# The 128-point transform of the FFN moved from the hidden activations to the down weights

**Trace summary.** How to read it: one execution, slowest core, us unless ns; L and a number is a source line. 1 busy time by engine, 2 the same in 40 slices (tenths; PEclk the granted TensorE clock), 3 DMA queues, 4 the chain that set the end, 5 groups by cost and what they waited for, 6 DMA issues and landing times. The chain is left out here.

```text
span 294.5 us, 4710 instructions
## 1 busy us (share of the span) xinstructions
PE 273.1 (93%) x1813; PEld 237.4 (81%) x1816; DVE 238.0 (81%) x441; ACT 147.0 (50%) x238; POOL 10.0 (3%) x30
## 2 busy tenths in 40 slices
PE   8789399979999999999999999977999999999993
PEld 3445265869999999999999989766899989999862
DVE  1969998897996999899898856799668895878683
ACT  2898750106655664555655433322147773673630
POOL 0200000020000000000000005000000000000000
PEclk9999959999999999999999999999999999999998
DMA  6950499916171755546300085094000000000003
GB/s 234 419 213 19 146 364 434 425 76 212 49 277 26 298 164 189 221 146 240 115 0 3 0 323 249 16 378 178 0 2 0 0 3 0 2 1 2 0 0 71
DMA packets 6567, 40.47 MB, mean 137 GB/s; under 512 B 1169, under 2 KB 1425, under 8 KB 5266
## 3 DMA queue, kind: packets, MB, share of 16 engines
q1 hardware_dynamic: 6546, 40.18, 36.4%
HBM read 39.13 MB, written 0.52 MB: 135 GB/s over the span
## 5 line engine op out<-in xcount | busy, mean ns | idle before, releaser
L876 PE MATMUL bank<-s_xt_hi,s_gu_hi 128*128 128x256 f32 x120 | 34.0, 283 | 0.0
L877 PE MATMUL bank<-s_xt_lo,s_gu_hi 128*128 128x256 f32 x120 | 33.9, 283 | 0.0
L878 PE MATMUL bank<-s_xt_hi,s_gu_lo 128*128 128x256 f32 x120 | 33.9, 282 | 0.0
L994 PE MATMUL bank<-s_xf_hi,s_f_lo 128*128 128x256 f32 x128 | 31.1, 281 | 0.0
L994 PE MATMUL bank<-s_xf_hi,s_f_hi 128*128 128x256 f32 x128 | 31.1, 281 | 0.0
L459 ACT CAST s_xt_hi<-bank 128x512 fp32r<-128x512 f32 x10 | 5.9, 587 | 40.6 <-PE bank L668 34.9
L1515 DVE TENSOR_TENSOR s_f_lo<-s_ffn_raw,s_f_hi 128x1024 fp32r<-128x1024 f32 x16 | 19.6, 1225 | 6.1 <-ACT s_f_hi L592 6.1
L994 PEld LDWEIGHTS bank<-s_xf_hi,s_f_hi 128*128 128x128 f32 x128 | 24.1, 188 | 0.4
L994 PEld LDWEIGHTS bank<-s_xf_hi,s_f_lo 128*128 128x128 f32 x128 | 24.1, 188 | 0.3
L877 PEld LDWEIGHTS bank<-s_xt_lo,s_gu_hi 128*128 128x128 f32 x120 | 23.0, 191 | 0.2
L876 PEld LDWEIGHTS bank<-s_xt_hi,s_gu_hi 128*128 128x128 f32 x120 | 23.0, 191 | 0.3
(11 more groups left out here) (253 smaller groups left out, 713.1 us busy)
## 6 DMA issues: line engine op xcount, KB each, us to landing
s_moe_raw<-moe_gu SPq DMA_DIRECT2D x16, 768.0 KB, 5.9
s_ffn_raw<-ffn_w SPq DMA_DIRECT2D x4, 2048.0 KB, 9.8
s_moe_raw<-moe_dn SPq DMA_DIRECT2D x8, 768.0 KB, 4.4
s_big_raw<-att_w SPq DMA_DIRECT2D x4, 1024.0 KB, 8.7
s_big_raw<-down_w SPq DMA_DIRECT2D x1, 4096.0 KB, 25.2
s_l_raw<-l_w SPq DMA_DIRECT2D x1, 2560.0 KB, 15.2
out<-s_h SPq DMA_DIRECT2D x4, 128.0 KB, 2.3
s_tok_w<-tok_w SPq DMA_DIRECT2D x1, 256.0 KB, 2.7
```

What stands on the lines that cost most here:

```text
L876: pe.matmul(dst, w_hi, xt_hi[:, k, :], start=(k == 0), stop=False)
L877: pe.matmul(dst, w_hi, xt_lo[:, k, :], start=False, stop=False)
L878: last = pe.matmul(dst, w_lo, xt_hi[:, k, :], start=False, stop=(k == KC - 1))
L994: pe.matmul(tb(j, n)[:, 0:TOK], M[w][j][:, k, n * P:(n + 1) * P], M["xf_hi"][:, k, :], start=(w == "w_hi" and k == 0), stop=False)
```

**Old kernel.**

- median of 3 runs (all): 296.05 us (294.83, 296.05, 296.13)
- profiled execution, its own time: 296.34 us
- its span: 294.5 us
- busy, TensorE / VectorE / ScalarE: 273.1 / 238.0 / 147.0 us
- TensorE busy, 178 to 214 us (second attention): 31.57 of 36.00 us
- TensorE busy, 280 to 294.5 us (the end): 9.24 of 14.50 us
- 12 `keep_warm` ahead of the expert stage begin: at 57.62 us
- expert stage's first product begins: at 67.09 us
- TensorE's granted clock over the profiled run: 0.984 of full

**Task.**

```python
h = h + attn1(layernorm(h))            # second attention, 16 heads, 4 key heads
x = fwht(layernorm(h) * SU_ug) / 64    # over 512
g = x @ W_gate.T * (Wscale_ug[I:] * 64)
u = x @ W_up.T * (Wscale_ug[:I] * 64)  # I = 2048
x = fwht((silu(g) * u) * SU_dp) / 64   # over 2048 = 16 chunks of 128
h = h + x @ W_down.T * (Wscale_dp * 64)
```

**Patch.** The 128-point transform is taken off the hidden values (`rotate`, the split of `h` and the copy `hd_copied` go; `within_pairs` reads `h` itself) and put on the down weights. `turn(i)` multiplies chunk `TURNS[i]` of the raw down weights (128 x 512, fp32) by the Hadamard matrix into a bank, and `turned_back(i)` copies it back on ScalarE. Four of the 16 turns stand in the first attention's waits, ahead of the first fold; four ahead of the second attention, four inside it and four behind it, each in the place of `keep_warm` products. The last fold piece waits for all of them. The down weights are now loaded ahead of the second attention's weights. The diff, with the context cut down:

```diff
@@ -170,14 +170,17 @@
         fwh_ready, fw_ready, fg_done, fu_done = sem("fwh_ready"), sem("fw_ready"), sem("fg_done"), sem("fu_done")
-        fsilu, fglu, fh_hi, fh_ready = sem("fsilu"), sem("fglu"), sem("fh_hi"), sem("fh_ready")
-        hd_done, hd_copied, hd_read = sem("hd_done"), sem("hd_copied"), sem("hd_read")
+        fsilu, fglu = sem("fsilu"), sem("fglu")
+        turn_done, turned, hd_read = sem("turn_done"), sem("turned"), sem("hd_read")
         u_raw, u_hi, u_ready, wdh_ready, wd_ready, down_done = sem("u_raw"), sem("u_hi"), sem("u_ready"), sem("wdh_ready"), sem("wd_ready"), sem("down_done")
...
         XT_BANK = (1, 2, 1, 2, 1)
+        TURNS = (0, 4, 8, 12, 1, 5, 9, 13, 2, 6, 3, 7, 10, 14, 11, 15)
+        TURN_BANK = (7, 3, 7, 7, 7, 6, 2, 7, 1, 1, 5, 1, 0, 4, 0, 4)
+        TURNS_FIRST = 4
@@ -241,10 +244,7 @@
             M["silu"] = [sb(f"fs{j}", [P, TOK], F32, s) for j in range(2)]
-            M["h"] = [sb(f"fh{j}", [P, TOK], F32, s) for j in range(2)]
-            M["h_hi"] = [sb(f"fhh{j}", [P, TOK], F32R, s) for j in range(4)]
-            M["h_lo"] = [sb(f"fhl{j}", [P, TOK], F32R, s) for j in range(4)]
-            M["a"] = sb("fa", [P, 2, TOK], F32, s)
+            M["h"] = [sb(f"fh{j}", [P, 4, TOK], F32, s) for j in range(2)]
             M["u"] = sb("u", [P, 4, TOK], F32, s)
@@ -366,9 +366,9 @@
             sp.dma_start(wsdp[:], ws_dp.to_broadcast([P, C])).then_inc(ld_small, 16)
-            sp.dma_start(l1_raw[:], l1_w).then_inc(ld_l1, 16)
             sp.wait_ge(side_done, 8)
             sp.dma_start(big_raw[:], down_w).then_inc(ld_down, 16)
+            sp.dma_start(l1_raw[:], l1_w).then_inc(ld_l1, 16)
             for p in range(2, PAIRS):
@@ -458,6 +458,11 @@
                          ).then_inc(xt_hi_ready, 1)
+
+            def turned_back(i):
+
+                act.wait_ge(turn_done, i + 1)
+                act.copy(down_raw[:, TURNS[i], :], bank[TURN_BANK[i]][:]).then_inc(turned, 1)
@@ -530,7 +535,10 @@
+            for i in range(3):
+                turned_back(i)
             xt_high(2)
+            turned_back(3)
             xt_high(3)
@@ -580,7 +588,11 @@
+            turned_back(4)
+            turned_back(5)
             xt_high(4)
+            turned_back(6)
+            turned_back(7)
             xt_high(5)
@@ -605,15 +617,22 @@
             q_out(1)
+            turned_back(8)
             f_high(1)
...
             exp(3, L["sc"][:, 2, 1, 0:4], L["sc"][:, 3, 1, 0:4])
+            turned_back(9)
+            turned_back(10)
+            turned_back(11)
             act.activation(spare1[:], neg_half[:], ACT.Silu)
...
             xt_high(8)
+            for i in range(12, 15):
+                turned_back(i)
             xt_high(9)
+            turned_back(15)
             for n in range(2):
@@ -621,7 +640,7 @@
                 if c == 0:
-                    act.wait_ge(fold_done, 1)
+                    act.wait_ge(fold_done, 2)
                 if c >= 4:
@@ -642,17 +661,8 @@
                     u_high(f // 4 - 1)
-                act.wait_ge(fglu, f + 1)
-                if f >= 4:
-                    act.wait_ge(hd_done, f - 3)
-                act.copy(M["h_hi"][f % 4][:], M["h"][j][:]).then_inc(fh_hi, 1)
                 for c in wd_of(f):
                     wd_high(c)
-                if f % 4 == 3:
-                    act.wait_ge(hd_done, f)
-                    if f >= 4:
-                        act.wait_ge(hd_read, f // 4)
-                    act.copy(M["a"][:], tb(0, 3)[:].rearrange("p (i n) -> p i n", i=2)).then_inc(hd_copied, 1)
             wd_high(FC - 5)
@@ -706,6 +716,18 @@
                     pe.matmul(spare_bank[:, 0:TOK], ones_b[:, 0:P], ones_b[:, 0:TOK], start=True, stop=True)
+
+            def turn(i):
+
+                if i == 0:
+                    pe.wait_ge(ld_down, 16)
+                if i == TURNS_FIRST:
+                    pe.wait_ge(fold_done, 1)
+                earlier = [k for k in range(i) if TURN_BANK[k] == TURN_BANK[i]]
+                if earlier:
+                    pe.wait_ge(turned, earlier[-1] + 1)
+                pe.matmul(bank[TURN_BANK[i]][:], con[:, K_H:K_H + P], down_raw[:, TURNS[i], :], start=True, stop=True
+                          ).then_inc(turn_done, 1)
@@ -807,9 +829,11 @@
-            keep_warm(bank[3], 12)
+            for i in range(3):
+                turn(i)
             transposes(2, B["xn"], 0)
-            keep_warm(bank[3], 10)
+            turn(3)
+            keep_warm(bank[3], 2)
             pe.wait_ge(rw_ready, 1)
@@ -902,6 +926,8 @@
             for n in range(3):
+                if n == 2:
+                    pe.wait_ge(turned, TURNS_FIRST)
                 unit(n, False)
@@ -923,13 +949,17 @@
-            warm_up(2, bank[3], WARM[1])
+            turn(4)
+            turn(5)
             transposes(4, L["xn"], 0)
-            keep_warm(bank[3], 5)
+            turn(6)
+            turn(7)
             pe.wait_ge(w1_ready, KC)
...
                     pe.wait_ge(xt_hi_ready, 5 + t)
+                    if a == 0 or t == 1:
+                        pe.wait_ge(turned, 7 + t)
                     high_products(dst, t, lambda k: w1_hi[:, k, a:b], lambda k: w1_lo[:, k, a:b])
@@ -951,7 +981,8 @@
             for t in range(TILES):
-                warm_up(3 + t, bank[1], 3 + 5 * t)
+                for i in ((8,), (9, 10, 11))[t]:
+                    turn(i)
                 values(t)
@@ -960,10 +991,12 @@
+            pe.wait_ge(turned, 12)
             transposes(8, M["xn"], 0)
-            keep_warm(bank[0], GAP)
+            for i in range(12, 15):
+                turn(i)
             transposes(9, M["xn"], 1)
-            keep_warm(bank[0], FILL)
+            turn(15)
             def half_transform(j, x, first):
@@ -989,6 +1022,9 @@
                     pe.wait_ge(fglu, f - 1)
+                else:
+                    pe.wait_ge(turned, FC - 1 + f)
+
                 def by_high(n, k):
@@ -1012,15 +1048,6 @@
-            def rotate(f):
-
-                pe.wait_ge(fh_ready, f + 1)
-                if f >= 4 and f % 4 < 2:
-                    pe.wait_ge(hd_read if f % 2 else hd_copied, f // 4)
-                dst = tb(f % 2, 3)[:, f % 4 // 2 * TOK:(f % 4 // 2 + 1) * TOK]
-                pe.matmul(dst, had[:], M["h_hi"][f % 4][:], start=True, stop=False)
-                pe.matmul(dst, had[:], M["h_lo"][f % 4][:], start=False, stop=True).then_inc(hd_done, 1)
-
             def down_tile(c, t):
@@ -1035,11 +1062,8 @@
                 ffn_gu(f)
-                if f >= 1:
-                    rotate(f - 1)
                 if f >= 7:
                     down(f - 7)
-            rotate(FC - 1)
             for c in range(9, FC - 4):
@@ -1412,6 +1436,7 @@
                     dve.wait_ge(ld_down, 16)
+                    dve.wait_ge(turned, TURNS_FIRST)
                 o.settle()
@@ -1496,6 +1521,8 @@
             hidden_low(UNITS - 1)
+            o.settle()
+            dve.sem_inc(fold_done, 1)
             for t in range(TILES):
@@ -1606,6 +1633,7 @@
             xt_low(9)
+            dve.wait_ge(turned, FC)
             fold_piece(PAIRS - 1)
@@ -1616,11 +1644,10 @@
-                dve.wait_ge(hd_copied, g + 1)
-                dve.wait_ge(hd_done, 4 * g + 4)
-                odd = tb(1, 3)[:].rearrange("p (i n) -> p i n", i=2)
-                o.mark(dve.tensor_tensor(half_rotated[:, 0:2], M["a"][:], odd, ALU.add))
-                dve.tensor_tensor(half_rotated[:, 2:4], M["a"][:], odd, ALU.subtract).then_inc(hd_read, 1)
+                dve.wait_ge(fglu, 4 * g + 4)
+                even, odd = M["h"][g % 2][:, 0:4:2, :], M["h"][g % 2][:, 1:4:2, :]
+                o.mark(dve.tensor_tensor(half_rotated[:, 0:2], even, odd, ALU.add))
+                dve.tensor_tensor(half_rotated[:, 2:4], even, odd, ALU.subtract).then_inc(hd_read, 1)
@@ -1648,13 +1675,12 @@
                 dve.wait_ge(fu_done, f + 1)
-                dve.scalar_tensor_tensor(M["h"][j][:], tb(j, 1)[:, 0:TOK], wsu_c[:, f:f + 1], M["silu"][j][:],
+                if f >= 8:
+                    dve.wait_ge(hd_read, f // 4 - 1)
+                dve.scalar_tensor_tensor(M["h"][f // 4 % 2][:, f % 4, :], tb(j, 1)[:, 0:TOK], wsu_c[:, f:f + 1], M["silu"][j][:],
                                          ALU.mult, ALU.mult).then_inc(fglu, 1)
...
                     f_low(f + 2)
-                dve.wait_ge(fh_hi, f + 1)
-                dve.tensor_tensor(M["h_lo"][f % 4][:], M["h"][j][:], M["h_hi"][f % 4][:].bitcast(F32), ALU.subtract
-                                  ).then_inc(fh_ready, 1)
                 if f >= 4 and f % 4 < 3:
```

**Predicted.** TensorE was taken to set the pace in the FFN stage. From 296.05 us, minus 3.8 for products, minus 0.8 for waits, plus 0.4 around the second attention, gives 291.85; predicted 291.8 us, between 290.3 and 294.3.

**Effect.** The kernel now needs 1.3% less time.

The changed kernel takes 292.1 us (290.31 to 293.19, six runs) against 295.52 us before (294.65 to 296.83, six runs): 0.987 of the time, with an interval of 0.984 to 0.990, so the gain is small but clear of the noise. The forecast was 291.8 us, in a range of 290.3 to 294.3. Executions of one kernel differ with TensorE's granted clock: the changed kernel took 290.31 and 291.04 us at a mean clock of 0.994 and 292.92 to 293.19 us in three at 0.976 to 0.977, and the kernel before, in a later series of 17, took 294.83 to 295.00 us in six at 0.993 to 0.994.

A forecast was written before the change was run, and what follows sets the result against it.

The forecast's parts named there:

- The products: In the FFN, removing both rotating products of each of 16 chunks, 0.24 us a pair, saves 3.8 us, all on the path.
- The waits behind the last chunk: Behind the FFN's last chunk, TensorE's waits for u's low half, the last rotation and a split weight: 0.8 us back.
- The turns: Before the FFN, 16 fp32 products, 14 us, replace dummies and idle time; 0.4 us added around the second attention.
- The load: Before the first added product, near 57.6 us: with the order turned, 4 MB should land near 56 us.
- The other side: Load lands near 62 us, everything behind moves 4 us; second attention's bank waits cost 2 us: 298 us; slower 0.05.

**Why the prediction was right, and which of its terms were not.**

The time fell by 3.4 us in the medians (295.5 to 292.1 us; 0.987, 0.984 to 0.990), and the main cause is that the FFN, which goes at TensorE's pace, makes two products less per chunk of 128 hidden features: behind the ninth chunk, where the down products run too, a chunk went from 4.46 to 4.23 us, and two dummy products put back in their place made it 4.46 again. The second cause is the split of `h` (ScalarE's rounding and VectorE's subtraction), which no longer stands ahead of the down products that need the first and the last `u`. Of the 4.6 us that the profiled FFN and its end lost, the products cost 2.9 and the split 1.9 when each was put back alone.

- **The products: 16 pairs of 0.24 us, 3.8 us, all on the path.** The price of a pair held. The sum was too large: 14 pairs, 3.4 us, lie ahead of the last gate and up products. The last two lie in the end, where TensorE waits for VectorE anyway; with all pairs put back the end took 12.63 us, as without them (12.62). Of the 3.4 us about half a microsecond is swallowed where the first down products wait for the first `u`, since a slower TensorE waits less there: the chunk with this wait took 4.78 us against a pace of 4.23 in the changed kernel, and 4.55 against 4.46 with the products back. Put back alone, the products cost 2.9 us of the FFN and its end.
- **The waits behind the last chunk: 0.8 us back.** Too small, and the cause lies one engine further. The rounding and the subtraction stood between the last hidden chunk and its sums: 2.08 us before, 1.09 after, so the sums came 1.0 us sooner and not the 1.5 that the forecast named. All of it came through: the end fell by 1.00 us, and with the split alone put back it rose by 1.03. Of the two waits that the forecast counted, the one for the low half of `u` (0.36 us) went, and the one for a split weight stayed (0.18 us before, 0.19 after). The forecast had no term at all for the first `u`: with the split alone put back, the wait for it was 0.99 us instead of 0.31. Split and products put back one at a time cost 1.9 and 2.9 us of the FFN and its end, against 4.6 us that the change took from both: the two overlap by 0.3. This leaves nothing for the third thing that went, ScalarE's copy of half of the rotated values, though it was not put back by itself.
- **The turns: 0.4 us, around the second attention.** They cost nothing. With the turns left out and the old dummies in their places, the stretch from the first attention to the FFN took 159.23 us, against 159.15 with them, and the median was 291.99 us against 292.1. The sum closes to 0.6 us: 16 turns at 0.88 us are 14.1 us; what they displaced is 87 dummies (139 to 52) at 0.127 us (24 took 3.04), 11.0 us, and 3.7 us of waits (6.5 to 2.8), 14.7 in all. The waits that are left are ended by the same instructions as before. Whether the turns make a lower clock more frequent is open: the run with the products put back, which has the same turns, had a clock of 0.57 from 65 to 69 us and took 160.31 us for this stretch, but with the turns left out one of four executions was low too, at a mean clock of 0.978.
- **The load: down weights in place near 56 us.** They landed 18.4 us after their issue at 37.63, and TensorE took them up at 56.88. The margin is thin: in the run with the split put back, in the same order, they landed a microsecond later, and TensorE stood 0.57 us.
- **The other side: the load lands as late as before, near 62 us, and everything behind moves by 4 us.** With the second attention's weights loaded first again just this came, and cost more: 298.86 us, 1.010 of before. The stretch to the FFN grew by 7.4 us, as TensorE stood 5.54 us and then ran its three turns at half the clock.

That the total came so close is in part luck. The term for the products was 0.9 us too high, the split was about as much too low, and the turns' 0.4 us was not there. And the sum started from 296.05 us, 0.5 above the median of the six runs, and forecast a gain of 4.2 us where the medians show 3.4.

On the price of a turn the Trainium skill, FP8 and Floating Point Precision, section "TensorE Precision Notes", says that true fp32 makes four passes through the array. An estimate from that section is 4 x 512 columns at 2.4 GHz, 0.85 us; the trace agrees, as eight such products took 7.0 us, 0.88 each, before the change, and each is shown as two records.

**What to carry to other kernels.**

Where TensorE is kept busy with dummy products, count them as room: constant work (a transform of weights) could stand there at no cost here (159.15 us with it, 159.23 without), where its data had landed, its banks were free and the waits that end the stretch belong to other engines. When such work is taken off a loop at TensorE's pace, count the products that lie ahead of the last wait only, and look for what else left the chain to the end; here the split next to the products was worth 1.9 us when put back alone. Early work needs its load early: which of two loads is issued first decided between 0.987 and 1.010 of the time before.

**What the runs showed of the hardware.**

- Two loads issued on one queue 0.4 to 0.5 us apart came one after the other: the second attention's weights after 15.2 us and the down weights after 25.2, and in the turned order the down weights after 18.4 and the others after 24.9.
- With the old load order, the granted clock of TensorE was 0.50, 1.2 GHz, behind 5.54 us without work, and three fp32 products took 5.49 us instead of 2.82. The Trainium skill, TensorE: Matmul & The Clock Gate, section "What's actually happening", says that the clock is gated to half when the array idles and that activity releases it; this trace agrees. With the load in time the clock stayed at 1.00 through the same turns. It also fell with no such stall ahead: with the products put back it was 0.57 from 65 to 69 us, though TensorE had been busy for 7.62 of the 8.50 us from 56.5 to 65, and in the changed kernel it stayed at 1.00 there after 7.60 of 8.50. What made the difference is not shown.
- The same work on TensorE took 55.24 to 56.71 us up to the last low projection products in six profiled executions. In the two compared first, one half-clock stretch lasted longer before the change: from 36 to 50 us the granted clock was 0.76, against 0.88 in the changed kernel. The same transposes and dummies took 6.16 us before (37.50 to 43.66) and 4.80 in the changed kernel (38.13 to 42.93), which had come to them 0.63 us later; the difference is the 0.73 us that the profiles differ ahead of the change (timelines of TensorE, before, then changed):

```profile
37.50 3.19 PE L779 MATMUL bank<-s_side,s_ident_b 128*128 128x512 bf16 x7 [4.56 <-ACT s_side L449]
...
43.66 7.03 PE L787 MATMUL bank<-s_prod,s_con 128*128 128x512 f32 x16
```
```profile
38.13 2.81 PE L801 MATMUL bank<-s_side,s_ident_b 128*128 128x512 bf16 x7 [4.56 <-ACT s_side L449]
...
42.93 7.03 PE L809 MATMUL bank<-s_prod,s_con 128*128 128x512 f32 x16
```

A comparison of spans alone would have given the change these 0.73 us; cutting at shared places did not.
